# The prologue of a stencil and adapter kernel: B1 added by accumulating transfers, loads reordered, transposes of the identity on TensorE

**Profile.** How to read it: one execution, slowest core, us unless ns; L and a number is a source line. 1 busy time by engine, 2 the same in 40 slices (tenths; PEclk the granted TensorE clock), 3 DMA queues, 4 the chain that set the end, 5 groups by cost and what they waited for, 6 DMA issues and landing times.

```text
span 646.9 us, 12899 instructions
## 1 busy us (share of the span) xinstructions
PE 611.6 (95%) x3907; PEld 463.8 (72%) x3907; DVE 602.8 (93%) x909; ACT 542.3 (84%) x991; POOL 559.0 (86%) x490
## 2 busy tenths in 40 slices
PE   2894999999999999999999999999999999999994
PEld 0454777777878777777787777777787877777782
DVE  4899799999999999999999999999999999999965
ACT  0365799989999888999989988899999999988874
POOL 3056899999999999999999999999999999999951
PEclk9996999999999999999999999999999999999998
DMA  7866556666667766666667776666666776666452
GB/s 270 328 261 198 121 138 189 189 178 166 194 195 211 211 175 181 189 177 174 184 188 207 211 201 164 193 188 175 166 195 195 211 211 176 181 191 174 91 180 97
DMA packets 32735, 121.65 MB, mean 188 GB/s; under 512 B 3647, under 2 KB 4214, under 8 KB 27982
## 3 DMA queue, kind: packets, MB, share of 16 engines
q1 hardware_dynamic: 22656, 87.80, 36.1%
q0 software_dynamic: 9264, 33.05, 29.5%
q10 hardware_dynamic: 798, 0.59, 0.3%
HBM read 50.09 MB, written 38.31 MB: 137 GB/s over the span
## 4 chain that ended last, share of the span: by engine, by line
POOL 61%; issue 20%; PE 9%; DVE 4%; DMA 2%; ACT 2%; POOLq 1%; ACTq 0%; DVEq 0%
POOL Yp L347 20%; POOL C L340 12%; POOL D L321 9%; POOL D L323 8%; POOL U L330 5%; PE x_ps L622 4%; POOL var_eps L352 3%; POOL rstd L354 3%; DMA U<-in_L_cond_up_W_dram 2%; PE x_ps L666 2%; PE y_ps L656 1%; POOL Ym L337 1%; POOL Z L316 1%; DVE c_ym L795 1%; ACT u L402 1%
## 5 line engine op out<-in xcount | busy, mean ns | idle before, releaser
L340 POOL TENSOR_TENSOR C<-f,W 128x1024 f32<-128x1024 f32 x63 | 159.3, 2529 | 4.4 <-ACT W L430 0.3
L347 POOL TENSOR_TENSOR Yp<-u,c_yp 128x1020 f32<-128x1020 f32 (+1 forms) x63 | 149.7, 2377 | 0.0
L656 PE MATMUL y_ps<-comb,hT 128*128 128x512 f32 x256 | 131.0, 593 | 0.8 <-ACT hT L518 0.8
L666 PE MATMUL x_ps<-xT,downT 128*128 128x512 f32 x256 | 115.2, 593 | 0.7 <-ACT xT L496 0.7
L658 PEld LDWEIGHTS y_ps<-wide,xbT 128*128 128x128 f32 x512 | 64.0, 140 | 67.5 <-issue 67.5
L420 ACT ACTIVATE u_ps<-f,dt_u 128x1024 f32<-128x1024 f32 x64 | 71.4, 1116 | 47.3 <-DVE V L883 43.9
L907 DVE SCALAR_TENSOR_TENSOR y_ps<-y_ps,neg_mean,gamma 128x512 f32<-128x512 f32 x128 | 90.2, 751 | 4.6 <-ACT spent L479 4.6
L922 DVE SCALAR_TENSOR_TENSOR g<-y_ps,rstd,beta 128x512 f32<-128x512 f32 x128 | 89.7, 743 | 1.9 <-POOL rstd L354 1.6
L858 DVE TENSOR_TENSOR Z<-u_ps,c_z 128x1024 f32<-128x1024 f32 x63 | 77.1, 1224 | 10.6 <-ACT u_ps L420 6.9
L479 ACT ACTIVATE spent<-y_ps,neg_mean 128x512 f32<-128x512 f32 x128 | 87.0, 693 | 0.0
L883 DVE TENSOR_TENSOR V<-u_ps,D 128x1024 f32<-128x1024 f32 x63 | 77.2, 1225 | 8.4
(11 more groups left out here) (145 smaller groups left out, 1240.4 us busy)
## 6 DMA issues: line engine op xcount, KB each, us to landing
f<-in_x_dram SPq DMA_DIRECT2D x32, 1024.0 KB, 4.9
out_dram<-g SPq DMA_DIRECT2D x64, 512.0 KB, 3.1
U<-D POOLq DMA_DIRECT2D x63, 512.0 KB, 5.1
comb<-comb_dram SPq DMA_DIRECT2D x32, 258.0 KB, 4.3
comb_dram<-staged SPq DMA_DIRECT2D x1, 1032.0 KB, 4.3
c_c<-in_L_cond_B_grid_dram SPq DMA_DIRECT2D x1, 1024.0 KB, 7.1
c_xm<-in_L_cond_A_grid_dram SPq DMA_DIRECT2D x1, 1024.0 KB, 9.5
c_z<-in_L_cond_B_grid_dram SPq DMA_DIRECT2D x1, 1024.0 KB, 16.8
```

Source lines behind the costliest of these rows:

```text
L340: pool.tensor_tensor(out=C[:, h, :, :], in0=f[:, k, :, J], in1=W[:, :, :], op=ALU.mult).then_inc(s["c_done"], 1)
L347: pool.tensor_tensor(out=Yp[:, h, :, 0:n], in0=u[:, k, :, lo:lo + n], in1=c_yp[:, :, lo:lo + n], op=ALU.mult).then_inc(s["y_done"], 1)
L656: pe.matmul(y_ps[t][:, :], hT[:, t * P:t * P + P], comb[:, k, 0:DD], start=True, stop=False, skip_group_check=True)
L666: last = pe.matmul(x_ps[(CB + k) % 2][:, :], downT[:, c, :], xT[:, c, :], start=(c == 0), stop=(c == CB - 1))
```

**Starting point.**

| | before |
|---|---|
| median of 3 runs | 649.99 us |
| profiled execution: time, span | 648.7 us, 646.9 us |
| PE busy | 611.6 us (95%) |
| VectorE (DVE) busy | 602.8 us (93%) |
| GpSimd (POOL) busy | 559.0 us (86%) |
| ScalarE (ACT) busy | 542.3 us (84%) |
| moved by DMA | 121.65 MB |
| granted TensorE clock, mean | 0.988 |

**Computes.**

```python
Af = A_grid[None] * f[:, None]          # 2 grids
Bf = B_grid[None] * f[:, None]          # 3 grids
gradv_Af = _grad(Af[:, 0], 1) + _grad(Af[:, 1], 2)
gradvv_Bf = _grad2(Bf[:, 0], 1) + _grad2(Bf[:, 1], 2) + _grad(_grad(Bf[:, 2], 2), 1) + _grad(_grad(Bf[:, 2], 1), 2)
x = jnp.maximum(f + (-gradv_Af + gradvv_Bf * 0.5) * dt[:, None, None], 0.0)
...
hidden = _gelu_exact(jnp.einsum('bsd,ad->bsa', x, down_W) + down_b)
expert_out = jnp.einsum('bsa,boa->bso', hidden, expert_W[idx]) + expert_b[idx][:, None, :]
hidden = jnp.where(valid, expert_out, hidden) + domain_emb[idx][:, None, :]
y = jnp.einsum('bsa,da->bsd', hidden, up_W) + up_b + x
out = layer_norm(y) * ln_gamma + ln_beta
```

**Modification.**

- SyncE's queue loads B0 and A0 first, then the boundary rows of x, image 0, B1, A1, B2 and image 1. The expert matrices move to ScalarE's queue in two halves, before and behind down_W. up_W is loaded with four neighbouring rows in each partition, and its transposes write every fourth column.
- VectorE forms c_xp and c_xm before the boundary work, c_yp and the coefficients of the column ghosts within it. It no longer adds B1 to c_c and c_ym: GpSimd issues two accumulating transfers of B1 from DRAM, one into each tile.
- GpSimd adds the two vector tiles. ScalarE scales image 0 before it evicts down_W's transposes, and the weights W and the first stores of the table wait for the accumulating transfers.
- TensorE does 28 transposes of the identity before the boundary products, and two of the three groups of boundary products come behind down_W's transposes. The stages of the table lie in other tiles.

```diff
...
         row3 = lambda v: v[:, 0:3 * (DD + CB)].rearrange("p (n q) -> p n q", n=3)
-        stages = [staged[:, :, :], row3(xbT[:, :, :].rearrange("p c s -> p (c s)")), row3(xT[:, :, :].rearrange("p c s -> p (c s)")),
-                  row3(u[:, 1, :, :].rearrange("p t d -> p (t d)")), row3(firstG.rearrange("p n j d -> p (n j d)")), comb[:, :, :]]
+        stages = [staged[:, :, :], row3(u[:, 1, :, :].rearrange("p t d -> p (t d)")), row3(xbT[:, :, :].rearrange("p c s -> p (c s)")),
+                  row3(B1s.rearrange("p t d -> p (t d)")), row3(firstG.rearrange("p n j d -> p (n j d)")), comb[:, :, :]]
         stage_rows = [range(0, 4), range(4, 7), range(7, 10), range(10, 13), range(13, 16), range(16, 18)]
...
+        expert_in = [sem(f"expert_in{k}") for k in range(2)]
         f_in = [sem(f"f_in{k}") for k in range(2)]
...
         def _(sp):
+            sp.dma_start(c_c[:, :, :], grid_v[1][0]).then_inc(grid_in["B0"], 16)
+            sp.dma_start(c_xm[:, :, :], grid_v[0][0]).then_inc(grid_in["A0"], 16)
             for m in range(2):
...
                 sp.dma_start(far_f[NB * side:NB * side + NB, :], x[:, (S - 1, 0)[side], :]).then_inc(s["border_in"], 16)
-            sp.dma_start(c_c[:, :, :], grid_v[1][0]).then_inc(grid_in["B0"], 16)
-            sp.dma_start(c_xm[:, :, :], grid_v[0][0]).then_inc(grid_in["A0"], 16)
             sp.dma_start(f[:, 0, :, :], x_v[0]).then_inc(f_in[0], 16)
-            sp.dma_start(expert, expert_W.rearrange("e p a -> p e a")).then_inc(s["expert_in"], 16)
-            sp.dma_start(c_z[:, :, :], grid_v[1][2]).then_inc(grid_in["B2"], 16)
             sp.dma_start(B1s, grid_v[1][1]).then_inc(grid_in["B1"], 16)
             sp.dma_start(c_ym[:, :, :], grid_v[0][1]).then_inc(grid_in["A1"], 16)
+            sp.dma_start(c_z[:, :, :], grid_v[1][2]).then_inc(grid_in["B2"], 16)
             sp.dma_start(f[:, 1, :, :], x_v[1]).then_inc(f_in[1], 16)
...
                 sp.dma_start(comb_dram[rows_n[0]:rows_n[-1] + 1].rearrange("e p d -> p e d"), stages[n]).then_inc(comb_stored[n], 16)
-            for n in range(G):
+            sp.wait_ge(s["cym_in"], 16)
+            sp.wait_ge(s["cc_in"], 16)
+            for n in (1, 0, *range(2, G)):
                 comb_store(n)
...
             pool.dma_start(idx_i[:, :], expert_id.rearrange("(a b) -> a b", a=1)).then_inc(s["ids_in"], 16)
+            pool.wait_ge(s["vecs_in"], 96)
+            pool.tensor_tensor(out=vec_a, in0=vec_a, in1=vec_b, op=ALU.add).then_inc(s["vec_sum"], 1)
             for side in range(2):
...
                     pool.memset(w_edge[:, 2, side, :, j:j + 1], sign * EDGE[e] if e < 3 else 0.0).then_inc(s["pads_zeroed"], 1)
+            pool.wait_ge(s["coef_ready"], 3)
+            pool.dma_start(c_c[:, :, :].rearrange("p t d -> p (t d)"), grid_v[1][1].rearrange("p t d -> p (t d)"), accum_op=ALU.add).then_inc(s["cc_in"], 16)
+            pool.wait_ge(s["coef_ready"], 5)
+            pool.wait_ge(s["yghost_ready"], 2)
+            pool.dma_start(c_ym[:, :, :].rearrange("p t d -> p (t d)"), grid_v[1][1].rearrange("p t d -> p (t d)"), accum_op=ALU.add).then_inc(s["cym_in"], 16)
             def first_products():
...
                 pool.tensor_tensor(out=C[:, 0, :, :], in0=f[:, 0, :, 0:H], in1=W[:, :, :], op=ALU.mult).then_inc(s["c_done"], 1)
-                pool.wait_ge(s["coef_ready"], 6)
+                pool.wait_ge(s["coef_ready"], 5)
                 pool.tensor_tensor(out=Yp[:, 0, :, 0:H], in0=u[:, 0, :, 1:H + 1], in1=c_yp[:, :, 1:H + 1], op=ALU.mult).then_inc(s["y_done"], 1)
...
                     if not known(b):
-                        pool.wait_ge(s["coef_ready"], 9)
+                        pool.wait_ge(s["cym_in"], 16)
                     pool.tensor_tensor(out=Ym[:, h, :, 0:1], in0=u[:, k, :, H - 1:H], in1=c_ym[:, :, H - 1:H], op=ALU.mult).then_inc(s["ycol_done"], 1)
...
                     act.dma_start(grid_rows[p0:p0 + 4, :], grid[r0:r0 + 4, :]).then_inc(s["rows_in"], 16)
-            act.dma_start(upN.rearrange("p (c a) -> p c a", c=CB), up_W.rearrange("(c p) a -> p c a", p=P)).then_inc(s["up_in"], 16)
+            act.dma_start(upN, up_W.rearrange("(p c) a -> p (c a)", c=CB)).then_inc(s["up_in"], 16)
             act.wait_ge(s["vecs_zeroed"], 2)
...
             act.dma_start(vec_b[V_DOWNB:V_DOWNB + 1, :], down_b.rearrange("(a p) -> a p", a=1)).then_inc(s["vecs_in"], 16)
+            act.dma_start(expert[:, 0:E // 2, :], expert_W[0:E // 2].rearrange("e p a -> p e a")).then_inc(expert_in[0], 16)
             act.dma_start(downN, down_W).then_inc(s["down_in"], 16)
+            act.dma_start(expert[:, E // 2:E, :], expert_W[E // 2:E].rearrange("e p a -> p e a")).then_inc(expert_in[1], 16)
             act.wait_ge(s["weights_t"], 1)
...
                 elif known(b):
-                    act.wait_ge(comb_stored[3], 16)
+                    act.wait_ge(comb_stored[1], 16)
                 act.activation(u[:, k, :, :].rearrange("p t d -> p (t d)"), f[:, k, :, :].rearrange("p t d -> p (t d)"),
...
                 if isinstance(b, int) and b == 0:
-                    act.wait_ge(s["coef_ready"], 5 + 3 * h)
+                    act.wait_ge(s["cc_in"], 16)
                 act.activation(W[:, :, :], c_c[:, :, H * h:H * h + H], ACT.Identity, bias=one[:, :],
...
                 first = rows_n[0]
-                if n == 2:
-                    act.wait_ge(s["ghosts_ready"], 1)
+                if n == 3:
+                    act.wait_ge(s["coef_ready"], 5)
+                    act.wait_ge(s["yghost_ready"], 1)
                 if n == 4:
...
                     act.activation(stages[n][:, e - first, 0:DD], y_ps[e % R][:, :] if e < E else upT[:, :], ACT.Copy).then_inc(s["comb_sb_ready"], 1)
+            scale_half(0, 0, 0)
+            scale_by_dt(0, 0)
             act.wait_ge(s["weights_t"], 2)
             act.activation(downT[:, :, :].rearrange("p c a -> p (c a)"), x_ps[0][:, :], ACT.Copy).then_inc(s["weights_ready"], 1)
-            scale_half(0, 0, 0)
-            scale_by_dt(0, 0)
             act.wait_ge(s["bias_ready"], CB)
...
                     if isinstance(b, int) and b == 0 and c == 0:
-                        act.wait_ge(comb_stored[2], 16)
+                        act.wait_ge(s["ghosts_ready"], 1)
                     act.activation(xT[:, c, :], x_ps[(c + k) % 2][:, :], ACT.Relu).then_inc(s["x_taken"], 1)
...
             pe.wait_ge(s["wide_ready"], 3)
+            for n in range(28):
+                pe.transpose(y_ps[1][:, (n % CB) * P:(n % CB) * P + P], ident, ident)
             pe.wait_ge(s["rows_in"], 96)
...
             for c in range(CB):
-                last = pe.transpose(x_ps[1][:, c * P:c * P + P], upN[:, c * P:c * P + P], ident)
+                last = pe.transpose(x_ps[1][:, :].rearrange("a (p c) -> a c p", c=CB)[:, c, :], upN[:, c * P:c * P + P], ident)
             last.then_inc(s["weights_t"], 1)
-            for r in range(2):
-                last = pe.matmul(y_ps[2 + r][:, :], sels[:, 2 + r, :], grid_rows, start=True, stop=True)
-            last.then_inc(s["cz_ps"], 1)
-            pe.wait_ge(s["weights_ready"], 1)
-            pe.matmul(x_ps[1][0:2 * NB, :], sels[:, 4, 0:2 * NB], grid_rows, start=True, stop=True).then_inc(s["cf_ps"], 1)
             pe.wait_ge(s["vec_sum"], 1)
             pe.transpose(y_ps[1][:, 0:P], vec_a, ident).then_inc(s["vec_t"], 1)
+            pe.wait_ge(s["weights_ready"], 1)
             pe.wait_ge(s["vec_ready"], 1)
...
             last.then_inc(s["weights_t"], 1)
+            for r in range(2):
+                last = pe.matmul(y_ps[2 + r][:, :], sels[:, 2 + r, :], grid_rows, start=True, stop=True)
+            last.then_inc(s["cz_ps"], 1)
+            pe.matmul(x_ps[1][0:2 * NB, :], sels[:, 4, 0:2 * NB], grid_rows, start=True, stop=True).then_inc(s["cf_ps"], 1)
             pe.wait_ge(s["bias_ready"], CB)
-            pe.wait_ge(s["expert_in"], 16)
             for e in range(E):
...
                     pe.wait_ge(s["cz_read"], 1)
+                if e % (E // 2) == 0:
+                    pe.wait_ge(expert_in[e // (E // 2)], 16)
                 if e >= R:
...
         def _(dve):
+            dve.memset(grid_rows, 0.0).then_inc(s["rows_zeroed"], 1)
             dve.memset(vec_a, 0.0).then_inc(s["vecs_zeroed"], 1)
             dve.memset(vec_b, 0.0).then_inc(s["vecs_zeroed"], 1)
-            dve.memset(grid_rows, 0.0).then_inc(s["rows_zeroed"], 1)
             dve.memset(sels, 0.0).then_inc(s["zeroed"], 1)
...
             select(4, NB, 2, 0, 0.25).then_inc(s["sel_ready"], 1)
-            dve.wait_ge(s["dt_in"], 16)
-            for tile, factor in ((dt_u, 0.5), (dt_ps[0], 0.5), (dt_ps[1], 0.5), (dt_w[0], -1.0), (dt_w[1], -1.0)):
-                dve.tensor_scalar(tile[:, :], dt_all[:, :], factor, None, ALU.mult).then_inc(s["dt_ready"], 1)
-            dve.wait_ge(s["vecs_in"], 96)
-            dve.tensor_tensor(out=vec_a, in0=vec_a, in1=vec_b, op=ALU.add).then_inc(s["vec_sum"], 1)
             def row_ghosts():
...
```

(49 more changed lines are left out.)

**Predicted.** GpSimd ends last for most of the span, its loop untouched, so only an earlier loop start wins: 3.3 + 3.0 + 0.6 = 6.9 us, plus 2 us for up_W, makes 9 us; likeliest 641 us, 635 to 647.5 for 8 in 10.

**Outcome.** Change in run time: +1.8%.

The changed kernel takes 662.06 us (661.39 to 662.80), against 650.22 us for the kernel before in the same comparison: a ratio of 1.0184, 95% interval 1.0162 to 1.0205. It is slower by 11.8 us; faster by 9 us was forecast.

The account below looks back on a forecast made before the run.

Parts of the forecast that it names:

- forecast gain of 9 us: Prologue: the loop can start earlier, 6.9 us from VectorE's work in both halves plus 2 us from up_W.
- 3.3 us in the first half: Prologue, first half: with the expert products' start unmoved, ScalarE's copies of them end near 45.3 us, yielding 3.3 us.
- 3.6 in the second: Prologue, second half: VectorE's dropped grid sums yield 3.0 us, and small work 0.6 us.
- The last term: Start of TensorE's expert products: hangs on up_W, which comes in larger pieces, taken as 2 us earlier.
- up_W's 14.2 us in the chain: Prologue loads: up_W's 14.19 us on the chain was taken as what the expert products' start hangs on.
- The case named for the slower side: Prologue: transfers and small expert pieces hold second expert half until 38 us, copies end near 52.5, kernel 653 us; slower: 0.08.
- The price of the transfers: Prologue DMA: two added megabyte transfers at 5.8 us each megabyte add about 12 us of all 16 engines.
- What VectorE gives up: Prologue: VectorE's grid sums on the chain, about 13.2 us, not all coming through; second half 3.0 us plus 0.6 small work.
- The transposes: TensorE, prologue: the 28 transposes fall into idle time; no gain was counted for them.

**Why the prediction was wrong.**

**The main cause.** The kernel got slower, 662.1 us for 650.2, because down_W and the expert matrices reach the core at the very end of the prologue's loads. The first expert half was put on ScalarE's DMA queue ahead of down_W, as 512-byte rows. The DMA engines serve the queues of ScalarE and SyncE packet by packet in turn (269 packets beside 270 from 15 to 20 us), and SyncE's packets hold 8 KB, so down_W landed at 38.84 us, 31.6 us after its issue, and the 16 expert products started at 45.31 us instead of 28.23. With the expert loads alone put back on SyncE's queue down_W landed after 10.8 us and the kernel took 649.8 us, the time of the kernel before.

**The accumulating transfers share the blame.** From 20 to 40 us they took 50.3% of all 16 engines, 10.1 us of engine time, and pushed back the loads for which down_W waited. With VectorE adding B1 instead, and all queues as changed, down_W landed at 29.6 us and the kernel took 652.1 us: 10.0 us came back. Either edit alone returns nearly all, because the loss is no sum of two. Beside the changed kernel with both undone (649.5 us), the expert loads on ScalarE's queue alone cost 2.6 us and the accumulating transfers alone 0.3, which is within the noise, but together 12.6. The landing of down_W and the end of the expert products show why. With both undone they are at 17.5 and 49.2 us, with the expert loads alone on ScalarE's queue at 29.6 and 52.3: down_W is 12.1 us later and the products only 3.1, since without that delay they stand still until 34.4 us for VectorE. With the transfers added they are at 38.8 and 61.0 us: the next 9.3 us of down_W move the products by 8.7.

**The step that failed.** The forecast gain of 9 us was 3.3 us in the first half and 3.6 in the second, from grid sums that VectorE gives up, and 2 us by which the 16 expert products would start earlier, since up_W comes in larger pieces. The last term had the wrong sign and size: they started 17.1 us later. up_W did land at about 14 us instead of 18.2. But the start no longer hung on it: two things had been put between, down_W behind the expert rows, and two groups of boundary products (5.3 us) behind down_W's transposes. With down_W issued ahead of the expert rows the start came at 39.34 us, on the landing of the expert half, and the kernel took 656.1 us: those products and the transposes were worth 6.0 us. Where the loads were in time, with the expert loads back on SyncE's queue, the first product did start at 26.1 us, 2.2 us earlier; the rest of the products then waited for VectorE. The prediction had read up_W's 14.2 us in the chain as a matter of its own pieces; it should have asked, for each load, how many packets stand ahead in its own queue and how large the packets of the other queue are.

**The case named for the slower side**, given a chance of 0.08, had the mechanism in part: the second expert half held back until 38 us by the transfers and the small pieces, where the loads in fact ended near 40 us. It let only the second half of the products wait for that, and gave 653 us. In fact all 16 waited, for down_W and the products behind it, and their copies ended at 62.7 us where it had 52.5.

**The price of the transfers** was right in size: 12 us of engine time forecast, 10.1 measured, and down_W landed 9.3 us earlier without them. But it was set down as an objection and left out of the sum, without a reason.

**What VectorE gives up** in the second half, 3.6 us by the forecast, was right. From the scaling of the second half to the end of its last VectorE term before the loop it took 11.2 us before and 7.6 us after. The 3.3 us forecast for the first half could not show behind the late start.

**Where the expected gain went.** With both the queue order and the accumulating transfers undone the loads are in time, and still nothing is won: 649.5 us against 649.7. The trace shows what the new order brings. VectorE's boundary products, which free the accumulator banks for the third expert product, stand behind a column step that waits for A1, and here behind the two sums of B1 too. TensorE stands idle for 4.8 us and loses another 3.0 us to passes at its slower rate, 0.85 us instead of 0.43, so its expert products, begun 2.2 us earlier, end at 49.2 us instead of 43.6. The second half, which waits for ScalarE's copies of them, is scaled 2.1 us later than before, and of its gain of 3.6 us 1.5 are left. These go in the transfer that adds D to U: it takes 6.8 us instead of 5.5 and holds TensorE for 2.65 us. In its way may be the last store of the table and the loads of gamma and beta, issued 2 us later than before (54.3 to 55.2 us); that is argued from the times alone. That undoing these waits would bring the forecast 9 us was not tried and stays open.

**The transposes** of the identity were rightly given nothing: without the 28 the changed kernel took 662.3 us.

**What to carry to other kernels.**

A load's landing is set by the packets ahead of it in its own queue, each of which may have to wait for one packet of the other queue: don't put many small-row loads ahead of a small load that others wait for, while another queue has long rows to move. Taking small rows out of the other queue delays one's own loads as well: with the expert rows alone moved in the kernel before, up_W landed 3.7 us later. A sum handed from an idle engine to an accumulating transfer isn't free when the DMA engines are the busy ones; here VectorE had idle time for it and the DMA engines had none. Before moving a product behind another load, look at which wait it will then inherit.

**What the runs showed of the hardware.**

- From 20 to 40 us of the changed kernel the accumulating transfers moved 2.10 MB in 50.3% of all engines' time, 4.8 us for a megabyte; SyncE's queue moved 2.65 MB in 32.5%, 2.5 us for a megabyte. An accumulated byte thus took about twice the engine time of a loaded one.
- The granted clock as the profile gives it isn't proof at the start of an execution. Without the transposes the changed kernel shows 1.00 from 10 to 20 us, with them 0.55, yet the same four boundary passes take 3.75 and 3.78 us, and the kernel ends at the same time. In the kernel before the weight loads of the expert products come 0.85 us apart up to 30.10 us and 0.43 apart from 30.91, with 1.00 shown for both. Columns as in the windows above; first without, then with:

```profile
10.00:20.00 10.00, 6.95 (x17) 4.03 (x17) 7.24 (x10) 2.55 (x6) 2.08 (x26) 1.00 1.04 355
```

```profile
10.00:20.00 10.00, 6.98 (x17) 4.03 (x17) 7.23 (x10) 2.35 (x5) 2.23 (x26) 0.55 1.05 352
```
